# Preparing edges and nodes in one block, with casts on ScalarE, in a two-layer graph network

### Which function is being tuned?

```python
def _L0_gnn_ref(h, edge_index, edge_attr, distances, atom_z, node_mult, batch, W1, b1, W2, b2, emb, adaptW, gamma, beta):
    src, dst = (edge_index[0], edge_index[1])          # 412,500 edges sorted by dst, 12,500 nodes
    gate = jax.nn.silu(edge_attr @ W1.T + b1) @ W2.T + b2
    ei = emb[atom_z[src]]
    ej = emb[atom_z[dst]]
    adapt_logit = jnp.sum(ei * (ej @ adaptW.T), axis=-1, keepdims=True)
    gate = gate + adapt_logit
    cw = jnp.where(distances < CUTOFF, 0.5 * (jnp.cos(jnp.pi * distances / CUTOFF) + 1.0), 0.0)
    mj = node_mult[dst]
    msg = gate * h[dst] * (cw * mj)[:, None]
    agg = jax.ops.segment_sum(msg, src, num_segments=N)
    tot = jax.ops.segment_sum(mj, src, num_segments=N)
    agg = agg / jnp.clip(tot, 1e-08, None)[:, None]
    ...
def _L1_gnn_ref(inputs, norm, weight1, weight2, bias1, bias2, src, dst, rel_type):
    h1 = jax.nn.relu(jnp.einsum('ni,rij->nrj', inputs, weight1) + bias1)
    h2 = jnp.einsum('nrj,rjo->nro', h1, weight2)
    msg = h2[src, rel_type] * norm
    agg = jax.ops.segment_sum(msg, dst, num_segments=inputs.shape[0])
    return jax.nn.relu(agg + bias2)
x = _layernorm(x + _L0_gnn_ref(x, ...))
x = _layernorm(x + _L1_gnn_ref(x, ...))
```

### What does the change do?

The two blocks become one. VectorE's casts, the absolute value and a square go to ScalarE, and VectorE's other edge work is put between the pieces of the histogram. The node steps are unrolled and use the histogram's buffer once all its pieces have been counted, with two sets of inputs, each loaded when the step two before it has used its set. A part is now the upper 16 bits of the float32 remainder; VectorE makes two remainders by subtraction, and ScalarE copies the upper halves of all three into the stored rows. The doubles come after the last node step.

```diff
-        part_i = sb("part_i", [P, FLAT], I32)
+        high_i = sb("high_i", [P, FLAT], I32)
+        low_i = sb("low_i", [P, FLAT], I32)
         lo8 = sb("lo8", [P, FLAT], U8)
         bin_high = sb("bin_high", [P, FLAT], BF16)
         bin_low = sb("bin_low", [P, FLAT], BF16)
-        hi16, dst16 = bin_high[:].bitcast(I16), bin_low[:].bitcast(I16)
-        equal = sb("equal", [P, 2, PIECE, BIN_HIGH + BIN_LOW, TILES], BF16)
+        equal = sb("equal", [P, 2 * PIECE * (BIN_HIGH + BIN_LOW) * TILES], BF16)
+        pieces = equal[:].rearrange("p (s g m k) -> p s g m k", s=2, g=PIECE, k=TILES)
...
+        hi16 = c["dup_all"][:].rearrange("p g k -> p (g k)").bitcast(I16)
+        dst16 = bin_low[:].bitcast(I16)
+        inside = high_i[:].bitcast(F32)
+        apart = low_i[:].bitcast(F32)
+        same_k = low_i[:].bitcast(BF16)[:, 0:FLAT].rearrange("p (g k) -> p g k", k=TILES)
...
+        zrow = after_pieces(0, [2, NS], I32).rearrange("p (s e) -> p s e", s=2)
+        onehot = after_pieces(2 * NS, [2, NS], F32).rearrange("p (s e) -> p s e", s=2)
+        x_mult = after_pieces(4 * NS, [2, NODE_TILES, MW], F32).rearrange("p (s a f) -> p s a f", s=2, a=NODE_TILES)
+        whole_at = 4 * NS + 2 * NODE_TILES * MW
+        whole_size = 2 * PARTS * NODE_TILES * DW
+        whole = after_pieces(whole_at, [whole_size], F32).rearrange("p (s r a f) -> p s r a f", s=2, r=PARTS, a=NODE_TILES)
+        halves = equal[:, 2 * whole_at:2 * (whole_at + whole_size)].rearrange("p (s r a f h) -> p s r a f h", s=2, r=PARTS, a=NODE_TILES, h=2)
+        parts = after_pieces(2 * (whole_at + whole_size), [whole_size], BF16).rearrange("p (s a r f) -> p s a r f", s=2, a=NODE_TILES, r=PARTS)
...
+            def load_nodes(n):
+                s = n % 2
+                sp.dma_start(zrow[:, s, :], t["z"][n * NS:(n + 1) * NS].partition_broadcast(P)).then_inc(nodes_in[s], 16)
+                sp.dma_start(x_mult[:, s, :, :].rearrange("p a f -> p (a f)"),
+                             t["x_mult"][n * NS:(n + 1) * NS, :].rearrange("(p a) f -> p (a f)", a=NODE_TILES)).then_inc(nodes_in[s], 16)
+            def store_nodes(n):
+                sp.wait_ge(parts_ready, n + 1)
+                sp.dma_start(t["window_rows"][n * NS:(n + 1) * NS, :].rearrange("(p a) f -> p (a f)", p=P),
+                             parts[:, n % 2, :, :, :].rearrange("p a r f -> p (a r f)")).then_inc(parts_out[n % 2], 16)
...
+            sp.wait_ge(cast, 4)
+            sp.dma_start(flat_src, flat(t["dst_flat"])).then_inc(dst_flat_in, 16)
...
+            sp.wait_ge(piece_counted, 2 * CHUNKS)
+            load_nodes(0)
+            load_nodes(1)
...
+            for n in range(STEPS):
+                if n + 2 < STEPS:
+                    sp.wait_ge(looked_up, n + 1)
+                    sp.wait_ge(copied, n + 1)
+                    sp.wait_ge(node_step, 2 * n + 1)
+                    load_nodes(n + 2)
+                store_nodes(n)
...
+            v.tensor_scalar(high_i[:], flat_src, 10, None, ALU.arith_shift_right).then_inc(shifted, 1)
+            v.tensor_scalar(low_i[:], flat_src, 7, BIN_LOW - 1, ALU.arith_shift_right, ALU.bitwise_and).then_inc(shifted, 1)
...
+            count_piece(0)
+            v.wait_ge(cast, 3)
+            v.tensor_scalar(flat_src, flat_src, 7, None, ALU.arith_shift_right).then_inc(shifted, 1)
+            count_piece(1)
+            v.wait_ge(dst_in, 16)
+            v.tensor_copy(base_f[:], dst_i[0:1, :, 0]).then_inc(to_sum, 1)
+            count_piece(2)
+            v.wait_ge(dist_in, 16)
+            dists = c["cw_all"][:].rearrange("p g k -> p (g k)")
+            v.tensor_scalar(inside, dists, CUTOFF, 0.5, ALU.is_lt, ALU.mult).then_inc(inside_ready, 1)
+            count_piece(3)
+            v.wait_ge(magnitude, 1)
+            v.tensor_scalar(dists, dists, CUTOFF, None, ALU.min).then_inc(dist_clamped, 1)
+            v.wait_ge(summed, 1)
+            v.tensor_tensor(apart.rearrange("p (g k) -> p g k", k=TILES), dst_i[:],
+                            ps_base[:, 0:NG].unsqueeze(2).broadcast_to(COLS), ALU.subtract).then_inc(apart_ready, 1)
+            st.then(v.tensor_scalar(c["window_node"][:], ps_base[:, 0:NG], c["iota_pf"][:], None, ALU.add))
+            st.then(v.tensor_copy(base_i[:], ps_base[:, 0:NG]))
+            settle()
+            st.then(v.tensor_scalar(c["block"][:], base_i[0:1, :], 7, None, ALU.arith_shift_right))
+            st.then(v.tensor_scalar(offset_i[:], base_i[:], P - 1, None, ALU.bitwise_and))
+            settle()
+            count_piece(4)
+            st.then(v.tensor_scalar(c["in_first"][:], offset_i[:], c["iota_pf"][:], None, ALU.is_le))
+            st.then(v.tensor_scalar(c["in_next"][:], offset_i[:], c["iota_pf"][:], None, ALU.is_gt))
+            v.wait_ge(squared, 1)
+            st.then(v.tensor_reduce(far[:, 0:1], apart, AX.X, ALU.max))
+            settle()
+            st.then(v.tensor_scalar(far[:, 0:1], far[:, 0:1], float(P // 2) ** 2, None, ALU.is_gt))
+            count_piece(5)
             v.wait_ge(src_flat_in, 16)
-            st.then(v.tensor_scalar(part_i[:], src_flat[:], 7, None, ALU.arith_shift_right))
-            st.then(v.tensor_scalar(src_flat[:], src_flat[:], LOW - 1, None, ALU.bitwise_and))
+            v.wait_ge(squared, 1)
+            st.then(v.tensor_scalar(low_i[:], src_flat[:], 7, None, ALU.arith_shift_right))
             settle()
-            v.tensor_copy(hi16, part_i[:]).then_inc(ids_ready, 1)
-            v.tensor_copy(lo8[:], src_flat[:]).then_inc(ids_ready, 1)
-            v.wait_ge(dst_flat_in, 16)
-            v.tensor_copy(dst16, dst_flat[:]).then_inc(ids_ready, 1)
-            v.wait_ge(dst_in, 16)
-            v.tensor_copy(base_f[:], dst_i[0:1, :, 0]).then_inc(base_ready, 1)
+            v.tensor_scalar(src_flat[:], src_flat[:], LOW - 1, None, ALU.bitwise_and).then_inc(ids_split, 1)
+            count_piece(6)
+            v.wait_ge(cosine, 1)
+            st.then(v.scalar_tensor_tensor(dists, dists, 1.0, inside, ALU.add, ALU.mult))
+            count_piece(7)
...
+            def compare(n):
+                v.wait_ge(nodes_in[n % 2], n // 2 * 32 + 32)
+                if n >= 2:
+                    v.wait_ge(looked_up, n - 1)
+                v.tensor_scalar(onehot[:, n % 2, :], zrow[:, n % 2, :], c["iota_pf"][:], None, ALU.is_equal).then_inc(onehot_ready, 1)
+            def node_rows_of(n):
+                s = n % 2
+                if n >= 2:
+                    v.wait_ge(parts_ready, n - 1)
+                v.tensor_tensor(whole[:, s, 0, :, 0:H], x_mult[:, s, :, 0:H], x_mult[:, s, :, H:MW].broadcast_to([P, NODE_TILES, H]), ALU.mult)\
+                 .then_inc(node_step, 1)
+                if n + 1 < STEPS:
+                    compare(n + 1)
+                v.wait_ge(node_step, 2 * n + 1)
+                v.wait_ge(copied, n + 1)
+                v.tensor_tensor(whole[:, s, 1, :, :], whole[:, s, 0, :, :], halves[:, s, 0, :, :, 1], ALU.subtract).then_inc(node_step, 1)
+                v.wait_ge(node_step, 2 * n + 2)
+                v.tensor_tensor(whole[:, s, 2, :, :], whole[:, s, 1, :, :], halves[:, s, 1, :, :, 1], ALU.subtract).then_inc(rests_ready, 1)
+            compare(0)
...
+            for n in range(STEPS):
+                node_rows_of(n)
             blk, dup = c["blk_all"], c["dup_all"]
-            same_k = equal[:].rearrange("p s g m k -> p (s g m k)")[:, 0:FLAT].rearrange("p (g k) -> p g k", k=TILES)
+            v.wait_ge(out, 16 * (CHUNKS + 3))
+            v.wait_ge(ids_ready, 1)
+            v.wait_ge(cast, 5)
...
+            act.wait_ge(src_in, 16)
+            act.wait_ge(shifted, 1)
+            act.activation(bin_high[:], high_i[:], ACT.Copy).then_inc(cast, 1)
+            act.wait_ge(shifted, 2)
+            act.activation(c["src_all"][:], src_i[:], ACT.Copy).then_inc(cast, 1)
+            act.activation(bin_low[:], low_i[:], ACT.Copy).then_inc(cast, 1)
+            act.wait_ge(shifted, 3)
+            act.activation(c["blk_all"][:], src_i[:], ACT.Copy).then_inc(cast, 1)
+            act.wait_ge(iotas_copied, 1)
+            act.wait_ge(inside_ready, 1)
+            act.activation(c["cw_all"][:], c["cw_all"][:], ACT.Abs).then_inc(magnitude, 1)
             act.wait_ge(dist_clamped, 1)
             act.activation(c["cw_all"][:], c["cw_all"][:], ACT.Sin, bias=half_pi[:], scale=-PI / CUTOFF).then_inc(cosine, 1)
+            act.wait_ge(apart_ready, 1)
+            act.activation(apart, apart, ACT.Square, bias=middle[:]).then_inc(squared, 1)
+            act.wait_ge(ids_split, 1)
+            act.activation(hi16, low_i[:], ACT.Copy).then_inc(ids_ready, 1)
+            act.activation(lo8[:], src_flat[:], ACT.Copy).then_inc(ids_ready, 1)
+            act.wait_ge(dst_flat_in, 16)
+            act.wait_ge(piece_ready, 2 * CHUNKS)
+            act.activation(dst16, flat_src, ACT.Copy).then_inc(ids_ready, 1)
+            act.sem_inc(cast, 1)
+            def copies(n):
+                s = n % 2
```

(188 more changed lines are left out.)

105 lines of the change are left out of this document (removed).

### Where does the old version spend its time?

One profiled execution on the slowest core, in us unless ns is written; L12 is line 12 of the kernel. 1 busy time (PEld: TensorE's weight loads), 2 busy tenths in 40 slices (PEclk: granted clock), 3 DMA queues, 4 the chain that ended last, 5 costly groups with the idle time before them and its releaser, 6 DMA issues. The chain is left out here.

```text
span 9070.5 us, 164691 instructions
## 1 busy us (share of the span) xinstructions
PE 5244.2 (58%) x47508; PEld 4520.0 (50%) x47508; DVE 5167.9 (57%) x11305; ACT 2161.9 (24%) x5557; POOL 6335.7 (70%) x6478
## 2 busy tenths in 40 slices
PE   3666668888888888888657333333333333333332
PEld 3455557777767777777545333333333333333332
DVE  8766668888888888888697223223223223223223
ACT  0444444444444444444324000000000000000000
POOL 0677777777777777777600777777777777777775
PEclk9888878888888888888779555555555555555555
DMA  3433344454444454445433111111111111111111
GB/s 117 113 103 104 103 106 129 128 128 127 130 127 128 127 129 129 129 128 128 103 122 111 20 20 20 20 20 20 20 20 20 20 20 20 20 20 20 20 20 27
DMA packets 563846, 682.51 MB, mean 75 GB/s; under 512 B 198451, under 2 KB 425419, under 8 KB 562187
## 3 DMA queue, kind: packets, MB, share of 16 engines
q1 hardware_dynamic: 343147, 497.99, 20.9%
q0 software_dynamic: 206848, 162.58, 9.0%
q10 hardware_dynamic: 13728, 20.45, 0.6%
HBM read 565.14 MB, written 115.30 MB: 75 GB/s over the span
## 5 line engine op out<-in xcount | busy, mean ns | idle before, releaser
L801 POOL DMA_INDIRECT sorted_rows<-e_row,e_place x3232 | 3250.1, 1006 | 1244.1 <-issue 977.1
L2102 POOL DMA_INDIRECT e_rows_of<-h_rows,e_turn_row x3232 | 3056.7, 946 | 1329.7 <-issue 893.9
L2152 PE MATMUL e_ps_sum<-e_rows_of,e_same 128*128 128x48 f32 x6464 | 1462.0, 413 | 2600.2 <-DMA e_rows_of<-h_rows,e_turn_row 2600.2
L2152 PEld LDWEIGHTS e_ps_sum<-e_rows_of,e_same 128*128 128x128 f32 x6464 | 1408.8, 330 | 2653.4 <-issue 2653.4
L2175 DVE SCALAR_TENSOR_TENSOR agg<-e_ps_sum,in_first,agg 128x48 f32 x404 | 108.1, 268 | 2835.0 <-PE e_ps_sum L2152 2835.0
L2185 DVE TENSOR_SCALAR e_same<-e_ps_iota,low_all,norm_all 128x128 f32<-128x128 f32 x3232 | 1064.0, 402 | 0.0
L2132 ACT ACTIVATE e_turn_row<-row_all 128x8 int32 x400 | 83.4, 209 | 3920.7 <-DMA e_rows_of<-h_rows,e_turn_row 3920.7
L815 ACT ACTIVATE e_gated<-e_ps_gate,e_cw_adapt,cw_all 128x48 f32<-128x48 f32 x3232 | 956.9, 408 | 45.5 <-DVE e_cw_adapt L948 44.3
L824 ACT ACTIVATE e_type_row<-e_ps_z 119x1024 bf16<-119x1024 f32 x404 | 413.7, 1024 | 2078.6 <-PE e_ps_z L886 2074.4
L872 PE MATMUL e_ps_z<-e_is_high,z_table 104*128 104x512 bf16 x808 | 285.0, 439 | 778.7 <-DVE e_is_high L932 777.5
L917 PE MATMUL e_ps_emb<-e_back,e_in_node 128*128 128x49 f32 x5920 | 710.6, 275 | 0.0
(11 more groups left out here) (207 smaller groups left out, 7052.9 us busy)
## 6 DMA issues: line engine op xcount, KB each, us to landing
e_ids<-ids SPq DMA_DIRECT2D x808, 256.0 KB
e_back<-sorted_rows SPq DMA_DIRECT2D x296, 250.0 KB
e_attr<-in_attr SPq DMA_DIRECT2D x808, 80.0 KB
e_ids<-ids SPq DMA_DIRECT2D x404, 128.0 KB
sorted_rows<-e_row,e_place POOLq DMA_INDIRECT x3232
e_rows_of<-h_rows,e_turn_row POOLq DMA_INDIRECT x3232, 2.4
s_back<-sorted_rows SPq DMA_DIRECT2D x104, 250.0 KB, 2.6
e_window<-window_rows SPq DMA_DIRECT2D x404, 60.8 KB
```

The costliest lines, as they stand in the source:

```text
L801: nc.gpsimd.indirect_dma_start(t["sorted_rows"], bass.IndirectOffsetOnAxis(ap=place[tt.u][:, k:k + 1], axis=0), row[:, tt.u, k, :], None). ...
L2102: nc.gpsimd.indirect_dma_start(rows_of[:, s, k, :], None, t["h2"], bass.IndirectOffsetOnAxis(ap=turn_row[s][:, k:k + 1], axis=0)).then_inc ...
L2152: last = pe.matmul(ps_sum[u % 2][:, 0:H], same[:, u % 2, k, :], rows_of[:, u, k, :], start=(k == 0), stop=(k == TILES - 1))
```

### What were the times without the change?

| | us |
|---|---|
| median of 3 runs | 9057.88 (9051.76 to 9058.01) |
| the profiled execution, own time | 9072.27 |
| its span | 9070.5 |
| last instruction of `prepare` (VectorE, L388) | starts at 120.70 |
| last instruction of `prepare_nodes` (VectorE, L105) | starts at 236.98 |
| VectorE busy from 0 to 122 | 112.10 |
| ScalarE busy from 0 to 122 | 4.27 |
| VectorE busy from 153 to 233 | 66.87 |
| ScalarE busy from 122 to 250 | 0.00 |
| layer 0 edges from 250 to 4900: PE, VectorE, GpSimd busy | 3628.70, 3691.86, 3274.08 |

### What did the forecast say?

VectorE limited the preparation, then the shared load-store round the node steps: start 87 us, plus 83 to 170, doubles 21 to 191, closing 3: layer 0 near 194, 47 earlier. Less a few for contention and waits: 9014 us, range 8988 to 9042.

### Faster or slower?

The edit hardly moved the run time (-0.19%).

| | before | after |
|---|---|---|
| median of 16 runs, us | 9054.95 (9049.77 to 9059.14) | 9037.11 (9030.72 to 9043.8) |
| ratio to before | | 0.9981, 95% interval 0.9973 to 0.9989 |
| first multiply of the node steps starts | 130.80 | 88.23 |
| last subtraction or cast of the node steps ends | 237.31 | 196.65 |
| layer 0 starts | 241.26 | 222.34 |

The changed kernel is 17.8 us faster, 0.19%. Layer 0 starts 18.9 us sooner, which is the same within the spread of the runs. So the start of layer 0 is what is read here.

What follows compares the result with a forecast made beforehand.

Steps and rivals of the forecast that it cites:

- one for one: Whole preparation, a chain of blocks before layer 0 at 241.26 us: what it gives up comes off the end equally.
- The edge part: Preparation before the nodes: matmuls end at 74 us, counts and prefix sums at 87; node steps begin then instead of 130.00.
- the first compare: Start of the histogram in the edge work: possible at about 12.7 us instead of 20.81.
- the forecast's wait of 3.6 us ahead of the low bins: Histogram, after its early start: waits some 3.6 us for the cast of the low bins.
- The last piece: Histogram's end in the edge work: VectorE's work up to it sums to 70 us.
- A round of one input set: Node steps: load, lookup, split and store, shared by two steps; some 3.2 us each, 83 in all, to 170 us.
- The first part: Node step: compare, lookup, ScalarE's copies and split of 972 values end some 3.8 us after the step's start.
- that term: Node-step round: store issue and landing of a load add about 3 us.
- The landing: Landing of a load in the node-step round: lies between 2.2 and 3.9 us.
- The rival: Node steps: unshared round costs 5 us a step, nodes 130 us, time stays at 9058; within 0.2% 0.11, slower 0.03.
- closing the block: End of the preparation, after the doubles' 21 us to 191: adds 3 us, layer 0 starts near 194.

### Why was the prediction wrong in size?

The forecast was 9014 us, faster by some 44, and the kernel came out at 9037.11, faster by 17.8. The time lies inside its range (8988 to 9042), but the gain is 0.4 of the one forecast and, at 0.19%, falls within the 0.2% to which it gave a chance of 0.11. Of the 47 us by which layer 0 was to start earlier, 22 were to come from the edges (the node steps begin 43 us sooner, less 21 for the doubles that now stand behind them), and 20.8 did; 24 were to come from the node steps (83 us instead of 107), and those took 1.9 us more than before. The main cause of the measured outcome: the node steps, though they have much less work on VectorE, take 108.4 us instead of 106.5, because 24 of the 26 wait for a load that is issued only two steps ahead, behind a store; VectorE stood 63.5 us of that time waiting for loads. With four sets of inputs instead of two, and nothing else changed, the steps took 63.9 us, and the kernel was 60.8 us faster than before (8987.88 against 9048.69 us).

- *Layer 0 starts at the end of the preparation, so a saving there comes off the end one for one.* Right. The start of layer 0 moved by 18.9 us and the median by 17.8; with four sets by 63.5 and 60.8; with only the next load issued ahead of the store that stood before it on the queue, by 38.2 and 39.9.
- *The edge part is done at 87 us instead of 100, and the node steps begin then.* Right in the sum, 88.2, in part by luck, as two errors inside nearly cancel: the first compare was to start at 12.7 us and started at 18.05, as it waits for the second cast as well, which takes 2.9 us on ScalarE, behind a table load of 1.28 and a shift that took 3.4 us instead of 1.84. For the same reason the forecast's wait of 3.6 us ahead of the low bins was 0.45. The last piece was ready at 72.0 us instead of 70. The edge part alone, with the old block for the nodes behind it, started layer 0 at 230.2 us instead of 241.3.
- *The 26 node steps took 107 us before, 4.1 each.* Right as an average, but no step took that. The third one stood 11.27 us for its store, which took 17.6 us beside the last big loads, and the 24 steps from there on took 3.5 us each. So a step of 3.2 us could gain 0.3 on each of those, some 7 of the 24 us that were forecast; the rest lay in the first two steps and the stall, 22.3 us together. These waits did go, but the later steps became 0.8 us longer (4.3 us between compares instead of 3.5).
- *A round of one input set, from compare to compare, is 3.8 us to the end of the split plus some 3 us for issuing the store and landing the load, and is shared by two steps: 3.2 us a step.* This is the step that failed, in one term and in its sum. The first part measured 3.86 us, and two sets do share the round. Store issue, load issue and landing measured 5.0 us instead of 3: 0.46 from the store's issue to the load's, and 4.55 until the pair of loads had landed. So a round is up to 8.9 us (8.7 in the mean) and a step up to 4.4 (4.2 over all 26, as the first two sets are loaded ahead). The sum has a slip besides: 3.8 and 3 make 6.8 us a round and 3.4 a step, not 3.2, so by its own terms 88 us and not 83. Of the 28 us by which layer 0 came later than forecast (222.3 instead of 194) the steps make 25, 20 by the term that was too small and 5 by the slip; the rest is 1 us at their start and 2 behind them.
- *Why that term was too small.* The landing was put between 2.2 us, a store, and 3.9 us, a load of 512 KB; 3 us for it together with the store's issue (0.46) leaves some 2.5 for the landing. A load of 256 KB measured 3.7 us and one of 98 KB behind it 3.9; 128 KB, in the run that loads half the types, 3.3. The load of 512 KB was the row to take, and nearly whole; the trace of before even had such a pair, where 196 KB behind those 512 took 4.8 us. The 0.4 us by which the second load of the pair is issued later was left out. The store ahead of a pair is the smaller part: the first pair, with no store in flight ahead of it, was waited for until 3.98 us after its issue (76.88 to 80.86), against 4.55 in the round.
- *The rival: the round isn't shared and costs 5 us a step, so that nothing is gained.* The round is shared, and the nodes took 108.4 us and not its 130. That the node steps gain nothing came true all the same, by a round longer than forecast. The gain that is left comes from the edge part (11.0 us, with that part alone changed) and, by difference, from the joined block, which has no second start with first loads of its own (7.9).
- *The doubles take 21 us behind the node steps, and closing the block 3.* Right: 198.06 to 218.94, and 3.4 us from there to layer 0.

That neither bytes nor an engine set the pace is shown three ways: four sets moved nearly the same bytes and did the same work in 63.9 us; with only the load's issue put ahead of the store's, the mean round fell from 8.7 to 7.1 us and layer 0 started 19.3 us earlier; and with half the bytes of types a step fell only from 4.2 to 3.9 us, where a pace set by bytes would, in proportion, have made it 3.3. What part of the 3.7 us of a load belongs to issue, to memory or to the report of its end wasn't measured.

The Trainium skill, "DMA: Bandwidth & Descriptors", section "Anatomy of one DMA — SWDGE (gpsimd) path", gives a transfer on the software path a fixed cost of about 2.0 us and bytes at 436 GB/s on top; by that, as an estimate, 256 KB would take 2.6 us. The trace agrees that size counts for little (3.3 us for 128 KB, 3.7 for 256), but these loads, which the profile lists under its hardware queue and not its software queue, took 1.1 us longer than by that sum. The Trainium skill's main page, "Trainium Kernel Development and Optimization", section "Best Practices", advises to double-buffer. Here two sets left 63.5 us of waiting, and four left 4.5.

### What carries over to other kernels?

When a bulk load at the start is replaced by small loads that reuse a few buffers, follow one buffer all the way round: use, the operation that frees it, what stands ahead of its next load on the queue, issue and landing. That round divided by the number of buffers is a floor for a step, however light the engines' work is, and more buffers lower it (4.2 to 2.5 us a step here). For the landing take the measured time of a transfer of the same direction and of a similar size whole: from 128 to 512 KB it went only from 3.3 to 3.9 us here, while loads of 2 and 4 MB took 9.2 and 20.6. Put a load that is already free to go ahead of a store that still waits. And before a mean time per step is taken as what there is to gain, look whether all steps take it: here 4.1 us was 3.5 and a slow start with one stall.

### What did the runs show of the hardware that was not expected?

VectorE's first shift of the changed kernel took 3.42 us for 3,232 elements, where the same shape takes 1.82 to 1.84 elsewhere. A memset of GpSimd, which the change moved to a later time, lies across its start. The timelines of the two engines:

```profile
4.92 4.34 POOL L321 MEMSET agg<- 128x5096 f32 x1 [3.68 <-DVEq L358]
...
7.54 3.42 DVE L362 TENSOR_SCALAR pe_high_i<-pe_src_i 128x3232 int32<-128x3232 int32 x1 [2.74 <-DMA pe_src_i<-in_src]
10.88 1.82 DVE L363 TENSOR_SCALAR pe_low_i<-pe_src_i 128x3232 int32<-128x3232 int32 x1
```

The memset ends at 9.26 us and the shift at 10.96, 1.70 later: it looks held until the memset was over, rather than slowed. The four experiments bear this out, as the shift began at another time in each of them, when its input had landed. With the edge part alone, for one:

```profile
4.92 4.34 POOL L305 MEMSET agg<- 128x5096 f32 x1 [3.68 <-DVEq L342]
...
8.01 2.95 DVE L346 TENSOR_SCALAR pe_high_i<-pe_src_i 128x3232 int32<-128x3232 int32 x1 [3.21 <-DMA pe_src_i<-in_src]
```

In the five executions it began between 7.45 and 8.01 us and always ended at 10.96 or 10.97. In the kernel before, where the memset ran from 1.19 to 5.52, four small operations of VectorE that began at 3.06 to 3.32 us all ended at 5.61:

```profile
3.06 2.55 DVE L261 CAST iota_rowf<-iota_row 128x128 f32<-128x128 int32 x1
```

Not every operation is held: a memset of VectorE took 0.91 us inside that stretch (2.22 to 3.13), and as long outside it in the changed kernel. No run left GpSimd's memset out, so the cause is read from the timelines alone. The Trainium skill, "Trainium Architecture — The Big Picture", section "What this means for kernel authors", says that VectorE and GpSimd share a pair of ports under "an exclusive lock (not a bandwidth split)", which agrees with these timelines.
